# First edge layer: rows scaled per relation and transposed, in place of products with diagonal matrices

**Profile.** How to read it: one execution, slowest core, us unless ns; L and a number is a source line. 1 busy time by engine, 2 the same in 40 slices (tenths; PEclk the granted TensorE clock), 3 DMA queues, 4 the chain that set the end, 5 groups by cost and what they waited for, 6 DMA issues and landing times. The chain is left out here.

```text
span 2484.4 us, 24009 instructions
## 1 busy us (share of the span) xinstructions
PE 1846.0 (74%) x7189; PEld 1190.8 (48%) x7189; DVE 1269.9 (51%) x3626; ACT 852.0 (34%) x1491; POOL 813.0 (33%) x631
## 2 busy tenths in 40 slices
PE   3650059999999999952444699997899969998233
PEld 2450037777777777741222244443455535554223
DVE  4891757777777777634777243333223215453122
ACT  0110046766766676610111244443223213231000
POOL 0006124344344444306442311100432033322676
PEclk9995579999999999965555799999999989999676
DMA  4002024444444444313442211101221021111322
GB/s 109 0 0 61 12 111 172 172 176 168 172 180 164 173 184 161 154 33 100 117 121 87 102 42 51 51 35 54 85 65 61 33 68 61 54 42 48 116 84 78
DMA packets 94780, 233.27 MB, mean 94 GB/s; under 512 B 26180, under 2 KB 52149, under 8 KB 88758
## 3 DMA queue, kind: packets, MB, share of 16 engines
q1 hardware_dynamic: 72268, 175.44, 19.7%
q0 software_dynamic: 22400, 56.46, 7.8%
HBM read 92.21 MB, written 142.02 MB: 94 GB/s over the span
## 5 line engine op out<-in xcount | busy, mean ns | idle before, releaser
L1671 PE MATMUL PS<-big,xs 128*128 128x512 f32 x960 | 417.1, 593 | 2.3 <-ACT big L1600 2.3
L1654 PE MATMUL PS<-xs,big 128*128 128x512 f32 x640 | 288.1, 602 | 59.1 <-DMA big<-hn_d,idx 43.3
L1600 ACT ACTIVATE big<-PS 128x512 f32<-128x512 f32 x320 | 190.0, 597 | 383.3 <-PE PS L1654 382.8
L1550 DVE TENSOR_TENSOR_SCAN big<-big,PS 128x512 f32<-128x512 f32 x60 | 73.2, 1261 | 434.0 <-PE PS L1671 434.0
L1671 PEld LDWEIGHTS PS<-big,xs 128*128 128x128 f32 x960 | 182.4, 190 | 225.4 <-issue 224.5
L948 POOL TENSOR_TENSOR xs<-xs,bias_b 128x1024 f32<-128x1024 f32 (+1 forms) x40 | 92.7, 2317 | 393.0 <-ACT xs L451 393.0
L1654 PEld LDWEIGHTS PS<-xs,big 128*128 128x128 f32 x640 | 121.6, 194 | 202.7 <-issue 142.2
L1500 POOL DMA_INDIRECT big<-hn_d,idx x80 | 90.6, 1132 | 281.8 <-PE PS L1654 260.5
L496 PE MATMUL PS<-hT,wr 128*128 128x512 f32 (+1 forms) x400 | 179.8, 593 | 3.1 <-ACT hT L1624 2.2
L1106 PE MATMUL PS<-w,hT 128*128 128x272 f32 x632 | 162.0, 400 | 10.5 <-ACT hT L1041 10.5
L487 PE MATMUL PS<-wr,h 128*128 128x256 f32 x628 | 145.0, 384 | 23.3 <-ACT h L1062 23.3
(11 more groups left out here) (277 smaller groups left out, 3113.9 us busy)
## 6 DMA issues: line engine op xcount, KB each, us to landing
xt_d<-xh SPq DMA_DIRECT2D x39, 1056.0 KB, 3.9
xs<-in_x SPq DMA_DIRECT2D x39, 512.0 KB, 4.3
hn_d<-xh SPq DMA_DIRECT2D x39, 512.0 KB
yn_d<-xh SPq DMA_DIRECT2D x39, 512.0 KB, 3.0
out<-xs SPq DMA_DIRECT2D x39, 512.0 KB, 2.9
hn_d<-big SPq DMA_DIRECT2D x10, 512.0 KB, 4.8
hn_d<-h SPq DMA_DIRECT2D x10, 512.0 KB, 4.8
rt_d<-big SPq DMA_DIRECT2D x10, 512.0 KB
```

The lines of the kernel that those rows point to most:

```text
L1600: act.activation(filled(y)[:, 4 * z:4 * z + 4, t * P:(t + 1) * P], ring[n % RING].rearrange("p (j e) -> p j e", j=4), ACT.Copy)\
L1654: pe.matmul(ring[n % RING], rows[g % NR][:, t * D + c * P:t * D + (c + 1) * P], dg[g % 2][:, o:o + 512], start=True, stop=True).then_inc(t ...
L1671: last = pe.matmul(ps0[:, c * 512:(c + 1) * 512], w, filled(y)[:, j, :], start=(j == 0), stop=(j == 7))
```

**Timings so far.**

| | before |
|---|---|
| median of 3 runs | 2487.47 us (2486.65 to 2487.88) |
| the profiled execution's own time | 2486.11 us |
| its span | 2484.4 us |
| TensorE (PE) busy, share of the span | 1846.0 us, 74% |
| DVE busy | 1269.9 us, 51% |
| ScalarE (ACT) busy | 852.0 us, 34% |
| GpSimd (POOL) busy | 813.0 us, 33% |
| mean granted TensorE clock | 0.874 of full speed |

**Task.**

```python
msg = h[edge_src] * edge_norm[:, None]
seg = edge_rel * N + edge_dst
agg = jax.ops.segment_sum(msg, seg, num_segments=R * N)
agg = agg.reshape(R, N, NUM_BASES, SUBMAT_IN)
W = weight.reshape(R, NUM_BASES, SUBMAT_IN, SUBMAT_OUT)
out = jnp.einsum('rnbi,rbio->nbo', agg, W)
return out.reshape(N, NUM_BASES * SUBMAT_OUT)
```

**Change tried.** For k = 1 alone, DVE multiplies each gathered row by the 8 relation coefficients of its edge and so writes 8 scaled copies of the tile (128 x 2048 elements in one instruction, where the 8 diagonals were 128 x 1024). TensorE then turns each 128 x 128 piece of the copies by a transpose against the identity: four transposes fill a bank that one product of 128 x 512 filled. The buffer of the scaled copies holds one group (one part for each of 4 tiles); the diagonals' buffer held two groups in the same space. DVE now waits for the gathered rows, and for the transposes of the same tile of the group before; GpSimd's gathers wait for DVE's scaling in place of TensorE's products. The layers k = 2 and 3 keep their diagonals.

```diff
--- before.py
+++ after.py
@@ -1406,7 +1406,10 @@
     cut, cuts = Carve(m.work), Carve(m.xs)
     rows, hT = [cut(GD) for _ in range(NR)], [cut(4 * GD) for _ in range(2)]
     aT = [cut(GD) for _ in range(2)]
-    dg, wb = [cuts(G * J * P) for _ in range(2)], cuts(2 * R * P)
+    if k == 1:
+        dg, wb = [cuts(R * D) for _ in range(G)], cuts(2 * R * P)
+    else:
+        dg, wb = [cuts(G * J * P) for _ in range(2)], cuts(2 * R * P)
     h, oT = [b[:, :] for b in m.h], [b[:, :] for b in m.hT]
     if k < 3:
         rt = [cut(GD) for _ in range(2)]
@@ -1495,7 +1498,10 @@
 
             def gather(g):
                 u = g % NR
-                after(pool, turned, 16 * UNITS // 2 * (g - NR + 1) if k == 1 else 8 * (g - NR + 1))
+                if k == 1:
+                    after(pool, diags, G * (g - NR + 1))
+                else:
+                    after(pool, turned, 8 * (g - NR + 1))
                 for t in range(G):
                     pool.indirect_dma_start(
                         rows[u][:, t * D:(t + 1) * D], None, table,
@@ -1530,7 +1536,17 @@
             link = Link(dve, dve_own)
 
             def diagonals(g):
-                after(dve, turned, 8 * UNITS * (g - 1))
+                if k == 1:
+                    dve.wait_ge(rows_in[g % NR], 64 * (g // NR + 1))
+                    for t in range(G):
+                        at = (g * G + t) * R
+                        after(dve, turned, 16 * g - 8 + 2 * (t + 1))
+                        dve.tensor_tensor(
+                            dg[t].rearrange("p (r c) -> p r c", r=R),
+                            rows[g % NR][:, t * D:(t + 1) * D].unsqueeze(1).to_broadcast([P, R, D]),
+                            bc(coef[:, at:at + R], D), ALU.mult).then_inc(diags, 1)
+                    return
+                after(dve, turned, 8 * (g - 1))
                 for t in range(G):
                     at = (g * G + t) * J
                     last = dve.tensor_tensor(
@@ -1645,11 +1661,21 @@
                 if not 0 <= y < 2 * EG:
                     return
                 g = y // 2
+                if k == 1:
+                    c = y % 2
+                    for n, t, z in banks(y):
+                        pe.wait_ge(diags, G * g + t + 1)
+                        after(pe, tout, n - RING + 1)
+                        for r in range(4):
+                            at = (4 * z + r) * D + c * P
+                            last = pe.transpose(ring[n % RING][:, r * P:(r + 1) * P],
+                                                dg[t][:, at:at + P], m.ident[:, :])
+                        last.then_inc(turned, 1)
+                    return
                 pe.wait_ge(rows_in[g % NR], 64 * (g // NR + 1))
                 pe.wait_ge(diags, g + 1)
-                for n, t, z in banks(y):
-                    c = y % 2 if k == 1 else z
-                    o = t * J * P + (z * 512 if k == 1 else 0)
+                for n, t, c in banks(y):
+                    o = t * J * P
                     after(pe, tout, n - RING + 1)
                     pe.matmul(ring[n % RING], rows[g % NR][:, t * D + c * P:t * D + (c + 1) * P],
                               dg[g % 2][:, o:o + 512], start=True, stop=True).then_inc(turned, 1)
```

**Estimate beforehand.** TensorE was taken to bound the layer, busy for all 50.00 us of the stretch. Nine groups times 5.4 us saved, 49 us, with no gain in the first group, gave 2438 us, in a range of 2428 to 2452.

**Effect.** Change in run time: -2.5%.

The kernel after takes 2426.18 us (median of 4 runs, 2424.76 to 2427.26) against 2487.3 us (2486.65 to 2487.88). The ratio is 0.9754, with a 95% interval of 0.9737 to 0.9771: 61.1 us faster. The profiled execution took 2427.11 us, its span is 2425.4 us.

What follows compares the result with a forecast made beforehand.

Steps and rivals of the forecast that it cites:

- the transposes at half a product's price: TensorE filling a bank in the layer: four transposes of 0.109 us take 0.44 us, against 0.86 us for the product.
- ScalarE's part: Emptying a bank takes ScalarE 0.597 us, over TensorE's 0.44, so with four banks it paces each unit's second half.
- units of 3.9 and 4.4 us: Unit behind the product 3.9 us, behind the two turns 4.4; saving 3.0 and 2.4, about 5.4 us a group.
- DVE's doubled work hides: DVE's scaling grows from 4.62 to about 9.1 us a group, runs under own and product, done some 7 us early.
- the first group: Layer's first group: scaling at 2.3 us a tile comes behind the gathered rows TensorE awaits, eating that group's gain.
- the way to a slower end: Short ScalarE waits lower the granted clock, doubling product and transpose times through much of the layer: near 2600 us; slower 0.04.

**Why the prediction was right about TensorE and wrong about ScalarE.**

**The main cause.** To fill a bank with one 128 x 512 product took TensorE 0.86 us; four transposes take 0.44 us. TensorE is the engine that this layer waits for, so that difference shortens the time: a group went from 32.65 to 26.20 us, which over nine groups, with the first interval a little above that, is 58.3 us. With the products put back and everything else of the change kept, the kernel took 2490.16 us against 2486.93 before. The kernel before with its diagonals and all its waits kept, and only its banks filled by transposes of the diagonals (which leaves out the scaled rows), took 2420.86 us. The change was forecast at 2438 us in a range of 2428 to 2452; it took 2426.18, below the range. The direction, a gain of over 0.2% at a chance of 0.93, was right.

**Right: the transposes at half a product's price.** 0.109 us a transpose was taken from the two other turns of the same layer. In the unit behind the product (a unit is the filling of 8 banks; a group has one behind `product` and one behind the two turns) 32 of them took 3.50 us, 0.109 each.

**Wrong: ScalarE's part.** The forecast let ScalarE need 0.597 us to empty a bank, more than the 0.44 in which TensorE fills one, and so set the pace of the second half of each unit. This is the step that failed, by a term that was mis-sized: 0.597 us is how long one copy takes, and not the distance from one copy to the next. In this trace copies that wait for nothing overlap, and start every 0.490 us. The forecast had units of 3.9 and 4.4 us; they took 3.50 and 3.79. That is 6.45 us saved a group where 5.4 were forecast, some 9.5 us over nine groups.

In the unit behind the product ScalarE sets no pace at all: 3.50 us are 32 transposes. The ring has four banks, so the last bank of a unit can be filled when the fourth copy has ended. The first copy starts at 1519.11, so the fourth ends at about 1521.18 (three steps of 0.490 and one length of 0.597), and TensorE comes to the last bank at about 1521.47; with copies 0.597 us apart the fourth would end only at about 1521.50, an estimate, and TensorE would wait for it. In the other unit ScalarE costs 0.29 us, because it copies the turned rows (1.03 us) first: where that copy is still missing, in the layer's second iteration, that unit took 3.50 us.

How much of the miss is the pace? With the copies slowed to one every 0.576 us, by a small copy of 128 x 4 behind each, the units took 3.65 and 4.07 us. Carried on to 0.597 us (three steps from the first copy to the fourth, so 3 x 0.021 us more), that gives an estimate of 3.71 and 4.13 us, or 26.76 us a group: 0.56 us of the 1.05 us that were missed in a group. The other half lies in the rest of the forecast's 3.9 and 4.4 us, whose working the prediction does not give: no run parts it, and its cause stays open.

The trace of before could have shown it. Copies there stood 0.86 us apart, each idle for 0.26 us until TensorE, so their spacing said nothing on ScalarE's own pace. But at the end of a unit ScalarE goes straight on (L1600 copies a bank out, L451 normalises), and there the next instruction starts 0.49 us behind the copy (timeline of the kernel before; in brackets the idle time):

```profile
1529.21 0.60 ACT L1600 ACTIVATE big<-PS 128x512 f32<-128x512 f32 x1 [0.26 <-PE PS L1654]
1529.70 1.57 ACT L451 ACTIVATE h<-xh,ln 128x256 f32<-128x256 f32 x3
```

The Trainium skill, in "ScalarE: Activation LUTs", section "What ACT_TABLE_LOAD costs", gives 186 ns and 0.833 ns an element for such an instruction and says that back-to-back ones overlap by about 93 ns. By that page a copy of 512 elements would take 613 ns and start every 520 ns, an estimate; this trace has 597 and 490 ns, an overlap of 107 ns. It agrees in kind.

**Right: DVE's doubled work hides.** Forecast were about 9.1 us of scaling a group, done some 7 us before its first use; the trace has 8.90 and 7.05 us.

**Half right: the first group.** The forecast let DVE's scaling behind the first gather eat that group's whole gain. The scaling does cost 5.0 us there: from the layer's first instruction to its first product the kernel after takes 27.43 us, and the kernel before with its banks filled by transposes of the diagonals, with no scaling behind the gather, 22.43. But the group's two units gain 6.9 us: the kernel before took 29.34. So 1.9 us were left where nothing was forecast.

**Not seen: the way to a slower end, a lower clock in ScalarE's waits.** From the first product to the last (1404.5 to 1635 us) the granted clock stayed at 1.00 of full speed, the upper of its two levels, and TensorE had no idle time.

The rest is small: in the profiled executions the layer's tail took 2.0 us less and the rest of the program 3.2 us more, both for the same work. The forecast had nothing for either. So of the 61.1 us, against 49 forecast, the nine groups account for 58.3 and the first group for 1.9; what remains is of the size of the spread of the runs.

**What to carry to other kernels.**

Where one engine is busy all the time and another has room, moving a scaling out of a wide float32 product to the roomy engine can save what the product costs beyond a transpose (here 0.86 against 0.44 us a bank). What must be checked is the first use, when nothing is there to hide the new work: here it cost 5.0 us. When you ask whether a second engine will become the limit, take its pace from starts of instructions that wait for nothing, not from the length of one: here 0.490 against 0.597 us, and by the estimate above that was about half of what the forecast missed in a group.

**What the runs showed of the hardware.**

A small copy of 128 x 4 on ScalarE shows a length of 0.20 to 0.32 us in the trace (0.23 in the median), yet it moves the next copy back by only 0.09 us (0.576 against 0.490 us a bank); so the lengths of these instructions can't be added up to a time.

A float32 product of 128 x 512 shows in the trace as two matmul instructions, 0.43 us from start to start, together 0.86 us or 0.21 us for 128 columns. A float32 transpose of 128 x 128 shows as one, and they start every 0.109 us, each with its own weight load of 0.14 us beside it. That is a factor of 2. The Trainium skill, in "TensorE: Matmul & The Clock Gate", section "Terms", names a transpose mode that is four times faster for FP32; no run here shows a factor of four.

Transposes fill about 9.0 of the 26.2 us of a group (3.50, 3.79 and 1.74 us), and the granted clock stays at its upper level. In the run that put transposes of the diagonals into the kernel before, 64 transposes stand alone from 1390.01 to 1398.73 us, after 27.29 us in which TensorE was idle. The granted clock was 0.50 from 1390 to 1393 us and 1.00 from 1394 us on, before the first product started at 1398.73. So it rose to its upper level while TensorE did nothing but transposes. The same page says in "Part 4: PE-mode transpose" that full rate does not engage for transposes; this trace does not agree.
